# A selective scan and a gated recurrence in four chunks: the scan's output projection moved ahead of three input products at the chunk boundary

## The edit

At each boundary that has a next chunk, PE makes one input product (`xz` 0), then the four `o1`, then `xz` 1 to 3. The products `xd` and `dt`, which stood together ahead of `xt`, are parted: `xd` follows `xt`; `inp` comes next, ahead of the first two `o2`; `dt` comes after those. ACT copies `xz` 0 to 2, takes the root of the first norm, copies `xz` 3, then does `inp` and only then the exponentials. DVE copies `xd` after `ret` and no longer inside the norm. The order of the two banks follows.

```diff
         for s in range(NCH):
             nxt = s + 1 < NCH
-            uses += [("xz", s + 1, m) for m in range(4)] * nxt + [("o1", s, j) for j in range(4)]
-            uses += ([("xd", s + 1, 0)] + [("dt", s + 1, m) for m in range(4)]) * nxt
-            uses += [("xt", s, k) for k in range(KD)]
-            uses += [("o2", s - 1, j) for j in range(2)] * (s > 0) + [("inp", s, m) for m in range(KD)]
+            uses += [("xz", s + 1, 0)] * nxt + [("o1", s, j) for j in range(4)]
+            uses += [("xz", s + 1, m) for m in range(1, 4)] * nxt
+            uses += [("xt", s, k) for k in range(KD)] + [("xd", s + 1, 0)] * nxt + [("inp", s, m) for m in range(KD)]
+            uses += [("o2", s - 1, j) for j in range(2)] * (s > 0) + [("dt", s + 1, m) for m in range(4)] * nxt
             uses += [("o2", s - 1, j) for j in range(2, 4)] * (s > 0) + [("gate", s, m) for m in range(KD)]
...
-            def inputs(c):
+            def inputs(c, ms=range(4)):
...
-                for m in range(4):
+                for m in ms:
                     wait_full(act, "xz", c, m)
                     frees(act.activation(xp[:, m, :], bank_of("xz", c, m)[:, :], ACT.Copy), "xz", c, m)
+                if m < 3:
+                    return
...
                     if nxt:
-                        inputs(s + 1)
+                        inputs(s + 1, range(3))
                     root("a", s)
                     if nxt:
-                        step_exps(s + 1)
+                        inputs(s + 1, (3,))
                     for m in range(KD):
                         wait_full(act, "inp", s, m)
...
                     if nxt:
+                        step_exps(s + 1)
                         step_logs(s + 1)
...
                     norm_start(1e-5)
-                    if nxt:
-                        rows_bc(s + 1)
                     norm_end(lncount("a", s))
...
                         dve.sem_inc(ret_ready, 1)
+                    if nxt:
+                        rows_bc(s + 1)
                     if s:
                         x2_sums(s - 1, range(2))
...
                     if nxt:
-                        xz(s + 1, range(4))
+                        xz(s + 1, (0,))
                     pe.wait_ge(y_ready, s + 1)
...
                     if nxt:
-                        xd_dt(s + 1)
+                        xz(s + 1, range(1, 4))
...
-                    if s:
-                        pe.wait_ge(st_copied, TC * s + 2)
-                        block_b(s - 1, range(2))
+                    if nxt:
+                        dt_rows(s + 1)
                     pe.wait_ge(ret_ready, KD * (s + 1))
...
+                    if s:
+                        pe.wait_ge(st_copied, TC * s + 2)
+                        block_b(s - 1, range(2))
+                    if nxt:
+                        step_products(s + 1)
                     if s:
                         block_b(s - 1, range(2, 4))
```

More of the change, by code:

```diff
@@ L1753, in xz, with dt_rows @@
                                   [(w_in[:, k, m * P:(m + 1) * P], xTc[:, c % 2, k, :]) for k in range(KD)]), "xz", c, m)
-            def xd_dt(c):
+            def dt_rows(c):
                 wait_free(pe, "xd", c, 0)
@@ L1759, in xd_dt, with step_products @@
                 fills(product(bank_of("xd", c, 0)[0:96, :], [(w_xp[:, k, :], xp[:, k, :]) for k in range(ND)]), "xd", c, 0)
+            def step_products(c):
                 pe.wait_ge(xd_ready, c + 1)
@@ L1778, in _ @@
             xz(0, range(4))
-            xd_dt(0)
+            dt_rows(0)
+            step_products(0)
             xz(0, range(4, 8))
```

## The program it belongs to

```python
def _L0_attn_ref(x, W_in, W_xproj, W_dt, b_dt, A_log, D, W_out):
    xp, z = jnp.split(x @ W_in, 2, axis=-1)
    dlt, Bm, Cm = jnp.split(xp @ W_xproj, [64, 80], axis=-1)
    delta = jnp.clip(jax.nn.softplus(dlt @ W_dt + b_dt), 0.001, 0.1)
    y = _selective_scan(xp, delta, -jnp.exp(A_log), Bm, Cm)   # h = (1 + A dt) h + B dt x, y = sum C h
    return ((y + D * xp) * jax.nn.silu(z)) @ W_out

def _L0_xattn_ref(q, k, v, ...):                   # step by step over the tokens
    r = decay * r + kt * vt
    inp = (qt * r).reshape(B, D) @ Wi.T + bi
    gate = jax.nn.sigmoid(inp @ Wg.T + bg)
    state = jnp.tanh((gate * state + (1.0 - gate) * inp) @ A.T + inp @ Bm.T)
    out = state @ Wo.T + bo

x = _layernorm(x + _L0_attn_ref(x, ...))           # x1
x = _layernorm(x + _L0_xattn_ref(x, ctx, ctx, ...))  # x2
...                                                # four more layers, not touched
```

## The kernel as it stood

| what | value |
|---|---|
| time, median of 3 runs | 2166.85 us |
| time of the profiled execution | 2167.83 us |
| span of the profiled execution | 2165.9 us |
| busy PE | 1742.5 us (80%) |
| busy DVE | 1501.1 us (69%) |
| busy ACT | 943.6 us (44%) |
| busy POOL | 362.2 us (17%) |
| granted TensorE clock, mean | 0.895 |

### Profiler output for the unedited kernel

One profiled execution on the slowest core, in us unless ns is written; L12 is line 12 of the kernel. 1 busy time (PEld: TensorE's weight loads), 2 busy tenths in 40 slices (PEclk: granted clock), 3 DMA queues, 4 the chain that ended last, 5 costly groups with the idle time before them and its releaser, 6 DMA issues. The chain is left out here.

```text
span 2165.9 us, 42625 instructions
## 1 busy us (share of the span) xinstructions
PE 1742.5 (80%) x12948; PEld 1089.2 (50%) x12973; DVE 1501.1 (69%) x4130; ACT 943.6 (44%) x3076; POOL 362.2 (17%) x301
## 2 busy tenths in 40 slices
PE   6667888978878876856668988879999999747876
PEld 2113444444444444633346665546666666636665
DVE  5997999699879974358848787826666666513555
ACT  3443455345425531227746565525444455312220
POOL 0661355045405530000000000000000000020101
PEclk8889999999999996557869899989999999959998
DMA  5220121112112211019000000000000000032220
GB/s 179 68 68 22 50 58 49 42 49 58 40 32 49 58 30 69 0 64 233 5 0 2 1 0 0 1 6 6 6 6 5 5 5 0 1 88 83 84 85 8
DMA packets 54940, 87.35 MB, mean 40 GB/s; under 512 B 16127, under 2 KB 32896, under 8 KB 52161
## 3 DMA queue, kind: packets, MB, share of 16 engines
q1 hardware_dynamic: 53024, 82.02, 13.8%
q0 software_dynamic: 1824, 4.21, 0.6%
HBM read 70.44 MB, written 14.46 MB: 39 GB/s over the span
## 5 line engine op out<-in xcount | busy, mean ns | idle before, releaser
L1703 POOL TENSOR_TENSOR scan_out<-scan_out,bc 128x512 f32<-128x512 f32 x256 | 324.2, 1267 | 469.1 <-DVE gs L1165 377.5
L1826 PE MATMUL ybank<-scan_out,ident 128*128 128x512 f32 x512 | 307.7, 686 | 106.8 <-POOL scan_out L1703 106.2
L1205 DVE TENSOR_TENSOR_SCAN scan_out<-gbank,dbx 128x512 f32<-128x512 f32 x256 | 313.2, 1223 | 12.9 <-ACT gbank L697 1.8
L1800 PE MATMUL cbank<-gs,a_part 128*128 128x8 f16 x5120 | 175.0, 167 | 30.5 <-DVE gs L1197 22.6
L1826 PEld LDWEIGHTS ybank<-scan_out,ident 128*128 128x128 f32 x512 | 80.7, 197 | 226.5 <-POOL scan_out L1703 226.4
L697 ACT ACTIVATE gbank<-ee,a_coef 128x504 f32<-128x504 f32 x256 | 174.8, 683 | 6.9 <-issue 6.8
L1169 DVE TENSOR_TENSOR dbx<-um,bc 128x504 f32<-128x504 f32 x256 | 175.9, 687 | 0.1
L1722 POOL DMA_INDIRECT xs_dram<-x_row,pos_u x16 | 15.7, 980 | 950.9 <-DVEq L1640 946.3
L1800 PEld LDWEIGHTS cbank<-gs,a_part 128*128 128x128 bf16 x5120 | 153.4, 98 | 38.7 <-DVE gs L1197 32.9
L712 ACT ACTIVATE s_cur<-cbank 128x16 f32<-128x16 f32 x256 | 47.1, 184 | 243.3 <-PE cbank L1800 243.3
L1793 PEld LDWEIGHTS cbank<-pparts,identb 128*128 128x128 bf16 x768 | 61.1, 103 | 140.3 <-issue 127.4
(11 more groups left out here) (288 smaller groups left out, 3538.6 us busy)
## 6 DMA issues: line engine op xcount, KB each, us to landing
bc<-bcd SPq DMA_DIRECT2D x64, 512.0 KB, 4.8
w<-in_w SPq DMA_DIRECT2D x11, 1024.0 KB, 5.0
xs_dram<-no_row SPq DMA_DIRECT2D x1, 8995.0 KB, 61.4
m_xs<-xs_dram SPq DMA_DIRECT2D x11, 257.0 KB, 5.2
xTc<-in_xT SPq DMA_DIRECT2D x4, 512.0 KB, 4.6
ctxT<-in_ctxT SPq DMA_DIRECT2D x1, 2048.0 KB, 13.7
xtk<-in_x_tok SPq DMA_DIRECT2D x4, 512.0 KB, 9.6
x_row<-x2c SPq DMA_DIRECT2D x32, 64.0 KB, 2.1
```

Source lines behind the costliest of these rows:

```text
L1205: dve.tensor_tensor_scan(hh[:, u % 2].rearrange("p b t -> p (b t)"), gbank[u % 2][:, :], dbx[:, u % 2].rearrange("p b t -> p (b t)"), 0.0, ...
L1703: pool.tensor_tensor(hc[:, u % 2, :], hh[:, u % 2].rearrange("p b t -> p (b t)"), bc[:, u // 4, 1, :], ALU.mult).then_inc(hc_ready, 1)
L1800: ins = pe.matmul(cbank[u % 2][:, m * B:(m + 1) * B], a_parts[a][:, k, m * P:(m + 1) * P], gs2[:, g, k * B:(k + 1) * B], start=False, stop ...
L1826: pe.matmul(ybank[u % 4][:, :], ident[:, :], hc[:, u % 2, :], start=False, stop=True, skip_group_check=True).then_inc(hc_used, 1)
```

## Measured

Slower: a run takes 0.71% more time than it did.

| what | before | after |
|---|---|---|
| time, median | 2166.22 us (4 executions) | 2181.46 us (4 executions, 2179.20 to 2184.69) |
| ratio to before | | 1.0071, 95% interval 1.0054 to 1.0089 |
| time and span of the profiled execution | 2167.83 and 2165.9 us | 2182.42 and 2180.4 us |
| busy PE | 1742.5 us | 1753.0 us |
| busy DVE | 1501.1 us | 1501.2 us |

What follows compares the result with a forecast made beforehand. The prediction took DVE's chain of waits, from the start of the clips, to bound the second half of a boundary. Losses of 5.4 + 2 x 3.3 + 0.5, or 12.5 us, gave 2179 us, range 2171 to 2186.

Steps and rivals of the forecast that it cites:

- The forecast's one cause: At the boundaries, `dt` put behind almost everything starts the clips later: 409.7 instead of 406.38 at the second, 3.3 us.
- The clips set the end of a middle boundary: Second and third boundaries: the DVE chain starts with the clips, 6.6 us; all behind them shifts with them, 3.3 us each.
- The early `o1` gains 4 us at a middle boundary, but not at the end: Second boundary: `o1` starts near 382.7, not 386.81, 4 us early, yet the first clip comes 3.3 us later.
- At the first boundary the early `o1` gains nothing, as the context sum holds its evictions: First boundary: evictions of `o1` held until 189 us; three input products follow, clips move from 206.13 to about 212.3.
- The slack of the sigmoid: First boundary: the sigmoid had some slack, so of the clips' move from 206.13 to about 212.3 about 5.4 us come through.
- The sizes: 5.4, 3.3, 3.3 and 0.5 us: Forecast losses at the first, second, third and last boundaries, in that order; sum 12.5 us.
- the first two terms: Forecast losses at the first and second boundaries: 5.4 and 3.3 us.
- The last boundary: Last boundary: loses perhaps 0.5 us, as `o2` follows `inp`.
- The strongest way to the other side: Gate waits for `inp`, not clips: 3.5 us gained at each middle boundary, 1.5 at first; 2158 us; faster by over 0.2%: 0.06.

Runs made afterwards that it cites:

- either half of the change alone: Two runs against the kernel before: only the split input products with early `o1`, 2178.41 us; only the change's order behind `o1`, 2187.17 us.
- the first half of the change alone: Against the kernel before: one input product, `o1`, three input products; `xd` and `dt` stay together ahead of `xt`; 2178.41 us, ratio 1.0059.

## Looking back

### Why the prediction was right, and where its sizes were off

The forecast was 2179 us, in a range of 2171 to 2186; measured were 2181.46 us against 2166.22 before. The forecast's one cause is what the traces show: **the clips of the next chunk's step sizes start later, because the step products `dt` were moved behind `xt`, `xd`, `inp` and two `o2` on PE; at the first boundary, in addition, because three input products now follow a wait of PE that had covered them.** The first clip came 8.0, 4.4 and 2.5 us later at the first three boundaries, counted from the start of `zs`; the product with the gate, behind which the order is as before, came 7.3, 4.4 and 2.5 us later.

At the two middle boundaries (6.9 of the 13.2 us by which the boundaries grew) an experiment shows this: when `dt` was put straight behind `xd`, and DVE's clips ahead of all four `o2` sums, the gate product came within 0.7 us of before. At the first boundary (7.3 us) no run tells the two parts of the cause apart: with the early `o1` alone the gate product came 6.4 us later there, with the late `dt` alone 5.4 us, and with `dt` straight behind `xd` still 7.4 us. PE's wait for the context sum grew there from 6.70 to 10.76 us, and the three input products (5.31 us) stand behind it.

- *The clips set the end of a middle boundary.* Right. From the first clip to the gate product it took 13.94 and 13.96 us before, 13.94 and 13.95 after, 13.94 to 13.96 us with either half of the change alone. When `dt` was put straight behind `xd`, the clips started 5.9 and 4.4 us earlier than with the change, the gate product came 3.8 and 2.3 us earlier, the kernel took 2177.41 us, and only then did something else, PE's products, end the wait of the sums.
- *The early `o1` gains 4 us at a middle boundary, but not at the end.* Right. `o1` was seen on DVE 4.69 us after `zs` instead of 8.76. Beside the late `dt` it is worth something: with the input products put back ahead of `o1` the clips came 33.4 us after `zs` and the kernel took 2187.17 us, 5.7 us more than with the whole change. Taken alone, with `xd` and `dt` left together, the early `o1` made the kernel slower too (2178.41 us). At a middle boundary PE then had the same products ahead of `xd` as before, but waited 0.92 us for `zs` and 0.91 us for the copy of the last input product. So neither half helps: the first opens these waits, the second puts `xt`, `xd`, `inp` and `o2` ahead of `dt` and leaves PE idle for 5.7 and 5.3 us at the two middle boundaries while it waits for `x1`.
- *At the first boundary the early `o1` gains nothing, as the context sum holds its evictions.* Right: the last one came 22.6 us after `zs` before and 22.7 after. The slack of the sigmoid, put at 0.8 us, was 0.7.
- *The sizes: 5.4, 3.3, 3.3 and 0.5 us.* Measured 7.3, 4.4, 2.5 and -1.0. The sum, 12.5 us against 13.2, is closer than its terms, whose misses (1.9, 1.1, -0.8 and -1.5 us) partly cancel; that is luck. Another 1.4 us of the slower time lie outside the boundaries and were in no term. The mis-sized term of the first two is `xd`, which was put at 3.6 us from a row at the full clock. It took 5.37 us at the first boundary, 5.18 at the second and 3.67 at the third; the granted clock was 0.50 in most of it at the first two, behind a wait of PE for `x1` of 1.44 and 1.80 us and the transposes. In the trace with that wait filled by spare products `xd` took 3.67 us everywhere, the first clip came 1.6 and 1.5 us earlier, and the first two terms were 5.7 and 2.9 us, near the forecast. That the fill did it is not shown, as the time of that kernel did not fall (2181.80 us) and the same wait was followed by the full clock elsewhere.
- *The last boundary.* It was shorter by 0.96 us where 0.5 us more was forecast, and that is the clock: `o1` took 7.17 us there and 8.85 before, when the granted clock was 0.64 and 0.51 in its first two stretches of 2 us. Beside traces with a like `o1` the order costs what was forecast: 34.02 us from `zs` to the gate product against 33.41 with the early `o1` alone, which leaves the last boundary in the old order (`o1` 7.17 us in both), or 35.77 us with the late `dt` alone against 34.98 before (`o1` 8.86 and 8.85): 0.6 and 0.8 us.
- *The strongest way to the other side*, that the gate waits for `inp` and not for the clips, 2158 us: it did not happen. `inp` was indeed earlier (23.2 us after `zs` instead of 25.6 at the second boundary), and nothing came of it.

Left open: some 0.5 us in each of the second and third loop (0.3 to 1.0 us), which all the variants show as well, and which no run tried.

The Trainium skill says in "TensorE: Matmul & The Clock Gate", section "What's actually happening", that the clock gate leaves the array at one of two clocks, 1.2 and 2.4 GHz. The stretches of `xd` agree: 0.50 with the change and 1.00 with the filled wait, as shares of 2.4 GHz; the 0.93, 0.64 and 0.51 of other stretches are means over a change from one to the other.

### What to carry to other kernels

Before moving a product to an earlier place, ask what it stood in front of and what it filled. Here, at the first boundary, three input products had been made inside a wait of PE and cost nothing; moved behind `o1`, they left that wait 4.1 us longer and added 5.3 us to the row behind it. At a middle boundary they had filled 0.9 us of a wait and held up `o1` by 4.1 us, and moving them still gained nothing, as other waits opened. When a stage ends on one engine's long block of work (here DVE's, from the first clip to the next scan, which kept its length at the middle boundaries), count only when that block can start; finishing other inputs of it earlier is worth nothing. And a forecast that takes a product's time from a row at the full clock should leave room for the other level: here one term of 3.6 us measured 5.2 to 5.4 in two places of three.

### What the runs showed of the hardware that was not expected

The fall of the granted clock is not settled by the order of the work alone. With the change, `xd` at the second boundary followed a wait of 1.80 us and ran mostly at 0.50, in 5.18 us; with `dt` put straight behind `xd` the same products followed a wait of 1.81 us there, and `xd` took 3.67 us:

```profile
406.52 1.09 PE L1866 MATMUL gbank<-ident,x 128*128 128x128 f32 x8 [1.81 <-DVEq L1282]
408.02 3.67 PE L1741 MATMUL gbank<-xp,w_xp 128*96 128x512 f32 x8 [0.40 <-DVEq L1288]
```

These two kernels together have six such places, with waits of 1.44 to 1.81 us, and `xd` was slow in three of them; with the wait filled it was slow in none of three. So few places don't rule out chance. Executions of one kernel spread too: with the first half of the change alone they took from 2172.82 us at a mean granted clock of 0.898 to 2190.96 us at 0.885. That spread is wider than the 3 us which the filled wait was to bring back, so the times could not show them.
